# Expert stage of a fused vision-text layer: ranks by pairs of experts, shorter lookahead, last expert's second half in quarters

## The chip, the core and the metric

The kernel runs on one core of one Trainium2 chip. Its engines are TensorE (PE in the profile, its weight loads PEld), VectorE (DVE), ScalarE (ACT), GpSimd (POOL) and SyncE (SP); each runs its own queue of instructions in order, and they wait for one another by semaphores. The metric is the device time of one execution in microseconds (us), lower is better.

## What is computed

128 images are cut into 143 patches and projected to 128 numbers each; a class token and 32 text tokens are joined to them (176 tokens an image, 22528 in all). One layer of single-head attention follows, and then a layer of 8 experts, which is where the change lies. Every expert chooses the 1024 tokens on which its router probability is highest, works on them, and adds its weighted result to their rows:

```python
logits = x_flat @ Wr
probs = jax.nn.softmax(logits, axis=0)
vals, idx = jax.lax.top_k(probs.T, C)
selected = x_flat[idx]
h = jax.nn.gelu(jnp.einsum('ecd,edf->ecf', selected, W1) + b1[:, None, :], approximate=False)
out_e = jnp.einsum('ecf,efd->ecd', h, W2) + b2[:, None, :]
weighted = vals[..., None] * out_e
output = jnp.zeros_like(x_flat).at[idx.reshape(-1)].add(weighted.reshape(-1, Dd))
```

Here `x_flat` is the normalised attention output, D is 128, F is 512, C is 1024, and the softmax runs over all tokens.

## The kernel before

Up to about 720 us a loop over 64 pairs of images does the projection and the attention; it stores the attention output to `out` and its normalised form `xm` to a DRAM buffer, and keeps the router's logits. Then a search finds, for each expert, the probability of its 1024th token (to about 776 us). The change lies in what follows.

**From threshold to rows.** DVE joins the two halves of the threshold (`thr_b`, L1529, L1532) and `compare` marks, for four experts (a group g), which tokens lie at and above it (L1545). PE sums the marks down each column of tokens (`prefixes`, L796), ACT keeps the totals (L1138), PE sums these across columns (`ranks_before_columns`, L807 to L811), and DVE makes of them the rank at which each column begins (`first_ranks`, from L1554). For each pair of experts k, `choose(k)` (L1574, L1578) and PE's `prefix_changes(k)` make a table that ACT keeps (`keep_table`). For each expert e, `columns_begun(e)` (DVE, L1586), `lookup(e)` (PE, L841, 16 products into two banks, one for each half of the 1024 places) and `find_rows(e)` (DVE, L1596 to L1609) give `row`, the numbers of the chosen tokens as 8 chunks of 128. LOOK = 5 experts are looked up before the experts' own work begins; the others inside the loop below.

**The experts' work.** Each expert's 1024 tokens are two halves, n = 2e and 2e + 1. POOL gathers the tokens of `xm` with indirect DMAs, one for each chunk of 128 rows (`gather`, L1750), into a ring of RING = 3 experts. PE turns them (`turn_gathered`, L871), ACT keeps the turned form (L1160, `c_gT`), PE computes the router's logits of the chosen tokens again (`val_logits`, L879) and ACT their exponentials (L1164); `expert_up(n)` (L890) multiplies with W1, ACT applies Gelu (L1175), `expert_down(n)` (L902) multiplies with W2, and DVE's `weigh(n)` (L1642, L1647) adds the bias and multiplies with the probabilities into `y[n % 4]`. Then POOL adds the rows to `out` with indirect DMAs that accumulate, four for each half (`add_rows(n)`, L1760).

The order on each engine is written out by hand. PE takes, for each half n, `expert_up(n)`, at even n the turning of expert n // 2 + 1, `expert_down(n - 1)`, and at even n the `val_logits` of that expert; at odd n comes the next lookup. Only the second half of expert 7 is turned later, at n = 15. POOL first gathers experts 0, 1 and 2, then, for each expert e, gathers expert e + 3 and adds the two halves of expert e. Expert 7's eight gathers stand four ahead of expert 4's adds, two ahead of expert 5's and two ahead of expert 6's. Two experts may have chosen the same token, so `add_rows` of an expert's first half waits until all adds of the expert before have landed (L1758, semaphores `c_sc`). The gather of expert e waits until expert e - 3 has been turned (`c_t`) and until its rows are found (`b_ro`); `weigh` waits for the adds that read its buffer before.

## Time and profile before

| | us |
|---|---|
| median of 3 runs | 1003.22 |
| lowest and highest run | 1002.83, 1004.9 |
| profiled execution, its own time | 1003.29 |
| its span, first to last instruction | 1001.5 |

| engine | busy us | share of the span |
|---|---|---|
| PE | 899.0 | 90% |
| PE weight loads | 850.1 | 85% |
| ACT | 711.9 | 71% |
| POOL | 646.5 | 65% |
| DVE | 646.1 | 65% |

The shares are averages over the main loop, the search and the expert stage; the profiled execution is one of its own, 1.79 us longer than its span. In a row of the timeline the first number is the start and the second the duration, both in us; what stands in brackets is how long the engine was idle before it and what ended that. "issue" is time in which the engine waited for nothing that the profile shows. A row with x8 is eight instructions merged.

### The profile page before, as it was taken

How to read it: one execution, taken by the hardware profiler on the slowest of the kernel's cores; microseconds unless marked ns; L12 is line 12 of the kernel's file. 1: busy time of each engine (PE TensorE's matmuls, PEld its weight loads, DVE VectorE, ACT ScalarE, POOL GpSimd, SP SyncE). 2: the span in 40 equal slices, each digit the busy share in tenths (PEclk: the TensorE clock that was granted, in tenths of full speed). 3: DMA queues.
4: the chain of work that ended last, by engine and by line, in shares of the span. 5: the costliest groups of instructions: out<-in, count | busy, mean ns of one | idle time of the engine just before them, and what ended most of it. 6: DMA issues, size and time to landing. Idle time of an engine off the chain costs nothing.

```text
span 1001.5 us, 25376 instructions
## 1 busy us (share of the span) xinstructions
PE 899.0 (90%) x6911; PEld 850.1 (85%) x6911; DVE 646.1 (65%) x2351; ACT 711.9 (71%) x1691; POOL 646.5 (65%) x768
## 2 busy tenths in 40 slices
PE   7999999999999999999999999999645489997742
PEld 7999999999999999999999999999534367765641
DVE  6777777777777777777777777777667824211100
ACT  4888888888888888888888888887536145543211
POOL 3766776776677677667667767765200378888884
PEclk9999999999999999999999999999955579998956
DMA  7344344334434444443443443346420013333332
GB/s 242 97 125 122 109 120 124 110 108 129 115 109 120 125 109 114 125 111 109 121 125 109 119 123 109 108 130 212 92 54 0 25 51 44 42 40 43 37 38 24
DMA packets 108512, 99.36 MB, mean 99 GB/s; under 512 B 35263, under 2 KB 90047, under 8 KB 108223
## 3 DMA queue, kind: packets, MB, share of 16 engines
q1 hardware_dynamic: 96063, 90.36, 32.0%
q0 software_dynamic: 11264, 8.40, 6.3%
q10 hardware_dynamic: 1152, 0.20, 0.1%
q8 instruction: 16, 0.26, 0.1%
q14 instruction: 17, 0.14, 0.0%
HBM read 70.92 MB, written 27.98 MB: 99 GB/s over the span
## 4 chain that ended last, share of the span: by engine, by line
PE 79%; POOL 9%; DVE 6%; issue 3%; DMA 1%; ACT 1%; SPq 0%; DVEq 0%; ACTq 0%; POOLq 0%
PE bank L396 11%; PE bank L397 11%; PE bank L398 11%; PE bank L624 9%; POOL out L1760 7%; PE bank L569 4%; PE bank L667 4%; PE bank L634 4%; PE bank L659 3%; PE bank L890 3%; PE bank L663 3%; PE bank L902 2%; PE bank L580 2%; PE bank L637 2%; PE bank L645 1%
## 5 line engine op out<-in xcount | busy, mean ns | idle before, releaser
L1674 POOL TENSOR_TENSOR parts<-xs,parts 128x858 fp32r<-128x858 f32 x124 | 250.4, 2019 | 13.5 <-ACT parts L935 13.2
L951 ACT ACTIVATE shared<-bank,bup_s 128x352 f32<-128x352 f32 x256 | 134.7, 551 | 33.1 <-PE bank L398 33.1
L1686 POOL TENSOR_TENSOR rs<-rs,half_s 128x3 f32<-128x3 f32 x128 | 118.7, 928 | 10.0
L396 PE MATMUL bank<-parts 128*128 128x286 f32 x384 | 121.2, 316 | 1.4 <-DVE parts L1211 1.3
L935 ACT CAST parts<-xs 128x858 fp32r<-128x858 f32 x128 | 115.7, 904 | 8.3 <-DMA xs<-in_x 4.4
L1679 POOL TENSOR_TENSOR parts<-shared,parts 128x352 fp32r<-128x352 f32 x64 | 60.9, 951 | 88.5 <-ACT parts L956 88.5
L1750 POOL DMA_INDIRECT xs<-xm_dram,row x64 | 62.9, 983 | 84.5 <-DVE row L1609 65.3
L1760 POOL DMA_INDIRECT out<-lg_y,row x64 | 100.7, 1573 | 21.9 <-issue 18.6
L398 PE MATMUL bank<-parts 128*128 128x286 f32 x384 | 113.5, 296 | 0.0
L397 PE MATMUL bank<-parts 128*128 128x286 f32 x384 | 113.1, 295 | 0.0
L976 ACT ACTIVATE xm<-h,shift,rs 128x128 f32<-128x128 f32 x192 | 94.5, 495 | 15.8 <-POOL shift L1693 15.7
L1684 POOL TENSOR_TENSOR rs<-mv,eps_s 128x3 f32<-128x3 f32 x128 | 25.6, 200 | 123.3 <-DVE mv L1275 123.3
L624 PE MATMUL bank<-we_s,shared 128*128 128x136 f32 x768 | 99.3, 279 | 0.0
L624 PEld LDWEIGHTS bank<-we_s,shared 128*128 128x128 f32 x768 | 96.5, 190 | 0.0
L396 PE MATMUL bank<-xnT_hi,wup_lo 128*128 128x352 f32 x256 | 89.2, 348 | 1.1 <-ACT shared L951 0.7
L397 PE MATMUL bank<-xnT_hi,wup_hi 128*128 128x352 f32 x256 | 83.0, 324 | 0.0
L398 PE MATMUL bank<-xnT_lo,wup_hi 128*128 128x352 f32 x256 | 82.6, 323 | 0.0
L966 ACT ACTIVATE kT<-bank,bkq_s 64x176 f32<-64x176 f32 (+1 forms) x192 | 66.9, 380 | 22.1 <-PE bank L398 21.3
L1642 DVE TENSOR_TENSOR lg_y<-bank,b_s 128x512 f32<-128x512 f32 x16 | 11.1, 692 | 109.8 <-PE bank L902 87.2
L989 ACT ACTIVATE shared<-bank,nmax 128x176 f32<-128x176 f32 x192 | 76.0, 405 | 8.0 <-DVE nmax L1257 6.8
L396 PEld LDWEIGHTS bank<-parts 128*128 128x128 f32 x384 | 72.7, 189 | 1.9 <-DVE parts L1211 1.0
L397 PEld LDWEIGHTS bank<-parts 128*128 128x128 f32 x384 | 72.4, 189 | 0.0
(211 smaller groups left out, 2523.5 us busy)
## 6 DMA issues: line engine op xcount, KB each, us to landing
xs<-in_x SPq DMA_DIRECT2D x128, 429.0 KB, 3.3
w_s<-in_w SPq DMA_DIRECT2D x2, 2048.0 KB
out<-h SPq DMA_DIRECT2D x64, 56.0 KB
xm_dram<-xm SPq DMA_DIRECT2D x64, 56.0 KB
out<-h SPq DMA_DIRECT2D x64, 55.5 KB
xm_dram<-xm SPq DMA_DIRECT2D x64, 55.5 KB
shared<-in_txt SPq DMA_DIRECT2D x64, 32.0 KB, 2.9
out<-h SPq DMA_DIRECT2D x64, 32.0 KB
```

The costliest lines, as they stand in the source:

```text
L396: pe.matmul(to, w_lo, x_hi, start=start, stop=False)
L397: pe.matmul(to, w_hi, x_hi, start=False, stop=False)
L398: return pe.matmul(to, w_hi, x_lo, start=False, stop=stop)
L624: last = pe.matmul(to[:, c * XD:(c + 1) * XD], chunk(hid[:, 2 + m, :], c), we2_s[:, m, :], start=(m == 0), stop=(m == 1))
L935: act.copy(xs_hi[:, part, :], xs[:, par, part, :]).then_inc(s_xh, 1)
L951: act.activation(hid[:, m, 0:2 * TOK], of[:, 0:2 * TOK], ACT.Relu, bias=bup_s[:, m:m + 1]).then_inc(s_ra, 1)
L966: last = act.activation(kT[m * DA:(m + 1) * DA, to:to + n], of[0:DA, first:first + n], ACT.Identity, bias=bkq_s[0:DA, :])
L976: last = act.activation(xm[:, par, c, :], h1[:, par, c, 0:D], ACT.Identity, bias=shift[:, 1, c:c + 1], scale=rs2[:, 1, c:c + 1])
L989: act.activation(prob[:, c, :], scored, ACT.Exp, bias=nmax[:, c:c + 1], accum_out=rsum[:, c:c + 1]).then_inc(s_exp, 1)
L1674: pool.tensor_tensor(xs_lo[:, part, :], xs[:, par, part, :], xs_hi[:, part, :].bitcast(f32), ALU.subtract).then_inc(s_xl, 1)
L1686: pool.tensor_tensor(rs[:, 1, :], rs[:, 0, :], half_s[:, 0:3], ALU.pow).then_inc(s_r[1], 1)
L1760: pool.indirect_dma_start(out=rows_dram, in_=y[:, n % 4, c, :], in_offset=None, out_offset=bass.IndirectOffsetOnAxis(ap=row[:, e, 4 * q + ...
```

## The change

LOOK goes from 5 to 3. `compare`, `prefixes`, `ranks_before_columns`, `keep_totals` and `first_ranks` take a pair of experts k instead of four, and are reordered on PE, ACT and DVE: both compares of group 0 first, then the first pair up to its expert 0's rows. `thr_b` is no longer made; one operation writes `spread`. `lookup` signals each half, `find_rows` can take one half (only expert 0 is done so), and `gather` waits for the rows of each half. In the experts' loop expert e + 1 is turned at odd n (behind expert e's second half's `expert_up`), and lookups come at even n. Expert 7 is three pieces (`piece`): its first half (n = 14), and two quarters of two chunks each (n = 15 and 16), each with its own turning, logits, exponentials, values, up, Gelu, down and weigh. Its gathers stand two ahead of the adds of each of experts 4, 5, 6 and 7. Not shown below: `first_ranks`, `compare` and `keep_totals` with their indices by pairs, the counts of semaphores that follow from the halves, and `expert_up`, `expert_down`, `weigh`, `add_rows`, which take their chunks from `piece(n)`.

```diff
-LOOK = 5
+LOOK = 3
...
+        def piece(n):
+
+            if n < 2 * E - 1:
+                return n // 2, range(4 * (n % 2), 4 * (n % 2) + 4)
+            at = 4 + 2 * (n - 2 * E + 1)
+            return E - 1, range(at, at + 2)
...
-            def prefixes(g):
-
+            def prefixes(k):
+
+                g, m = k // 2, k % 2
                 if g:
                     pe.wait_ge(b_ch, 2)
                 for w, ready in enumerate((b_eq, b_gt)):
-                    for e in range(g * HE, (g + 1) * HE):
+                    for e in range(2 * k, 2 * k + 2):
                         pe.wait_ge(ready, e + 1)
                         for b in range(BLK):
                             at = (e % 2 * BLK + b) * HALF
-                            last = pe.matmul(B[2 * w + e % HE // 2][:, at:at + HALF],
+                            last = pe.matmul(B[2 * w + m][:, at:at + HALF],
                                              gteq[:, w, e, b * 128:(b + 1) * 128], upto_b[:], start=True, stop=True)
-                        if e % 2:
-                            last.then_inc(b_px, 1)
-
-            def ranks_before_columns(g):
-
-                pe.wait_ge(b_to, 4 * g + 4)
-                if g:
+                    last.then_inc(b_px, 1)
+
+            def ranks_before_columns(k):
+
+                pe.wait_ge(b_to, 2 * k + 2)
+                pe.wait_ge(b_fr, k)
...
+                if k >= 2:
                     pe.wait_ge(b_ta, 2)
...
                 if e >= 1:
-                    pe.wait_ge(b_ro, e)
+                    pe.wait_ge(b_ro, 2 * e)
                 if e >= LOOK:
-                    pe.wait_ge(c_ve, e - LOOK + 2)
-                    pe.wait_ge(c_gT, 2 * (e - LOOK + 2))
+                    pe.wait_ge(c_ve, e - LOOK + 1)
+                    pe.wait_ge(c_gT, 2 * (e - LOOK + 1))
                 for c in range(CH):
                     for b in range(BLK):
                         last = pe.matmul(looked_up(e)[c // 4][:, (c % 4) * 96:(c % 4) * 96 + TW],
                                          begun[:, e % 2, b, c * 128:(c + 1) * 128], table[:, e, b, :],
                                          start=(b == 0), stop=(b == BLK - 1))
-                last.then_inc(b_lo, 1)
+                    if c % 4 == 3:
+                        last.then_inc(b_lo, 1)
...
             prefixes(0)
             ranks_before_columns(0)
+            prefixes(1)
             prefix_changes(0)
             lookup(0)
+            ranks_before_columns(1)
             prefix_changes(1)
-            prefixes(1)
-            ranks_before_columns(1)
+            prefixes(2)
+            ranks_before_columns(2)
             lookup(1)
+            prefixes(3)
             prefix_changes(2)
+            ranks_before_columns(3)
             prefix_changes(3)
             for e in range(2, LOOK):
...
+            def turn_quarter(r):
+                pe.wait_ge(c_gq[r], 32)
+                for c in range(2 * r, 2 * r + 2):
+                    last = pe.transpose(B[1][:, c * 128:(c + 1) * 128], g[:, (E - 1) % RING, 4 + c, :], ident_s[:])
+                last.then_inc(c_t, 1)
+
+            def val_logits_of_pieces(chunks, turned):
+                pe.wait_ge(c_gT, turned)
+                pe.wait_ge(c_ve, turned - E - 1)
+                for c in chunks:
+                    last = pe.matmul(B[0][:, c:c + 1], gT[:, (E - 1) % 2, c, :], wr_s[:, E - 1:E],
+                                     start=True, stop=True)
+                last.then_inc(c_v, 1)
...
-                    pe.wait_ge(b_ro, min(e + LOOK - 1, E))
+                    pe.wait_ge(b_ro, 2 * min(e + LOOK, E))
...
             val_logits(0)
-            for n in range(2 * E):
-                ahead = n // 2 + 1 if n % 2 == 0 and n // 2 + 1 < E else None
-                if n == 2 * E - 1:
-                    turn_gathered(E - 1, (1,))
-                    val_logits(E - 1)
+            for n in range(2 * E - 1):
+                e = n // 2
+                expert_up(n)
+                if n % 2 == 0:
+                    if n >= 2:
+                        expert_down(n - 1)
+                    if e + LOOK < E:
+                        lookup(e + LOOK)
+                elif e + 1 < E - 1:
+                    turn_gathered(e + 1)
                     expert_down(n - 1)
-                expert_up(n)
-                if ahead is not None:
-                    turn_gathered(ahead, (0, 1) if ahead < E - 1 else (0,))
-                if 1 <= n < 2 * E - 1:
+                    val_logits(e + 1)
+                else:
                     expert_down(n - 1)
-                if ahead is not None and ahead < E - 1:
-                    val_logits(ahead)
-                if n % 2 == 1 and n // 2 + LOOK < E:
-                    lookup(n // 2 + LOOK)
+                    turn_gathered(E - 1, (0,))
+            turn_quarter(0)
+            val_logits_of_pieces(range(0, 6), 2 * E)
+            expert_down(2 * E - 2)
+            expert_up(2 * E - 1)
             expert_down(2 * E - 1)
+            turn_quarter(1)
+            val_logits_of_pieces(range(6, 8), 2 * E + 1)
+            expert_up(2 * E)
+            expert_down(2 * E)
...
             keep_totals(0)
+            keep_totals(1)
             keep_table(0)
             keep_table(1)
-            keep_totals(1)
+            keep_totals(2)
+            keep_totals(3)
             keep_table(2)
             keep_table(3)
...
+            def keep_quarter(r):
+                act.wait_ge(c_t, 2 * E + r)
+                act.copy(gT[:, (E - 1) % 2, 4 + 2 * r:6 + 2 * r, :],
+                         B[1][:, r * 256:(r + 1) * 256].rearrange("p (c n) -> p c n", c=2)).then_inc(c_gT, 1)
+                act.wait_ge(c_v, E + r)
+                part = slice(0, 6) if r == 0 else slice(6, 8)
+                act.activation(vexp[:, E - 1, part], B[0][:, part], ACT.Exp, bias=ngmax[:, E - 1:E]
+                               ).then_inc(c_ve, 1)
...
+            for n in range(2 * E - 1):
+                gelus(n)
+                if n % 2 == 1 and n // 2 + 1 < E:
                     keep_gT(n // 2 + 1, (0, 1) if n // 2 + 1 < E - 1 else (0,))
-                if n == 2 * E - 2:
-                    keep_gT(E - 1, (1,))
+            for r in range(2):
+                keep_quarter(r)
+                gelus(2 * E - 1 + r)
...
-            dve.scalar_tensor_tensor(out=thr_b[:], in0=thr_i[:, 0:1], scalar=16, in1=thr_i[:, 1:2],
-                                     op0=ALU.logical_shift_left, op1=ALU.bitwise_or).then_inc(b_th, 1)
-            dve.wait_ge(b_th, 2)
-            dve.tensor_copy(spread[:].bitcast(i32), thr_b[:].to_broadcast([128, 128])).then_inc(b_sp, 1)
+            dve.scalar_tensor_tensor(out=spread[:].bitcast(i32), in0=thr_i[:, 0:1].to_broadcast([128, 128]), scalar=16,
+                                     in1=thr_i[:, 1:2].to_broadcast([128, 128]),
+                                     op0=ALU.logical_shift_left, op1=ALU.bitwise_or).then_inc(b_sp, 1)
...
-            def find_rows(e):
-
-                k = e % 2
-                dve.wait_ge(b_lo, e + 1)
-                for q in range(2):
+            def find_rows(e, halves=(0, 1)):
+
+                k, n = e % 2, 2 * e + halves[-1] + 1
+                dve.wait_ge(b_lo, n)
+                for q in halves:
                     looked = looked_up(e)[q][:, 0:384].rearrange("p (c n) -> p c n", c=4)
-                    last = dve.tensor_tensor(slot[:, k, 4 * q:4 * q + 4], number_s[:, 4 * q:4 * q + 4],
-                                             looked[:, :, HALF], ALU.subtract)
-                last.then_inc(b_sl, 1)
-                dve.wait_ge(b_sl, e + 1)
-                for c in range(CH):
-                    at = (c % 4) * 96
-                    last = dve.tensor_scalar(passed[:, c, :], looked_up(e)[c // 4][:, at:at + HALF],
-                                             slot[:, k, c:c + 1], None, ALU.is_le, ALU.add,
-                                             accum_out=place[:, k, c:c + 1])
-                last.then_inc(b_pl, 1)
-                dve.wait_ge(b_pl, e + 1)
-                for q in range(2):
+                    dve.tensor_tensor(slot[:, k, 4 * q:4 * q + 4], number_s[:, 4 * q:4 * q + 4],
+                                      looked[:, :, HALF], ALU.subtract).then_inc(b_sl, 1)
+                dve.wait_ge(b_sl, n)
+                for q in halves:
+                    for c in range(4 * q, 4 * q + 4):
+                        at = (c % 4) * 96
+                        last = dve.tensor_scalar(passed[:, c, :], looked_up(e)[q][:, at:at + HALF],
+                                                 slot[:, k, c:c + 1], None, ALU.is_le, ALU.add,
+                                                 accum_out=place[:, k, c:c + 1])
+                    last.then_inc(b_pl, 1)
...
             compare(0)
+            compare(1)
             first_ranks(0)
             choose(0)
             columns_begun(0)
+            find_rows(0, (0,))
+            find_rows(0, (1,))
+            first_ranks(1)
             choose(1)
             columns_begun(1)
-            find_rows(0)
-            compare(1)
-            first_ranks(1)
+            compare(2)
+            compare(3)
+            first_ranks(2)
             choose(2)
+            columns_begun(2)
+            find_rows(1)
+            first_ranks(3)
             choose(3)
-            for e in range(1, LOOK):
+            for e in range(2, LOOK):
                 columns_begun(e + 1)
                 find_rows(e)
...
+            for n in range(2 * E - 1):
+                e = n // 2
                 if n >= 1:
                     weigh(n - 1)
-                if n % 2 == 0 and n // 2 + 1 < E - 1:
-                    values(n // 2 + 1)
-                if n == 2 * E - 2:
-                    values(E - 1)
-                if n % 2 == 1 and n // 2 + LOOK < E:
-                    find_rows(n // 2 + LOOK)
-                    if n // 2 + LOOK + 1 < E:
-                        columns_begun(n // 2 + LOOK + 1)
+                if n % 2 == 0 and e + LOOK < E:
+                    find_rows(e + LOOK)
+                    if e + LOOK + 1 < E:
+                        columns_begun(e + LOOK + 1)
+                if n % 2 == 1 and e + 1 < E - 1:
+                    values(e + 1)
+            values_of_pieces(0)
+            weigh(2 * E - 2)
             weigh(2 * E - 1)
+            values_of_pieces(1)
+            weigh(2 * E)
...
             for e in range(RING):
                 gather(e)
-            half, quarter = CH // 2, CH // 4
+            quarter = CH // 4
             for e in range(E):
                 if e + RING < E - 1:
                     gather(e + RING)
-                elif e + RING == E - 1:
-                    gather(E - 1, range(half))
-                elif e + RING < E + 2:
-                    at = half + (e + RING - E) * quarter
+                else:
+                    at = (e + RING - E + 1) * quarter
                     gather(E - 1, range(at, at + quarter))
                 add_rows(2 * e)
                 add_rows(2 * e + 1)
+            add_rows(2 * E)
```

## Rows read from the trace of the kernel before

**Rows 1.** the page's part 4: the chain that ended last, by engine

```profile
PE 79%; POOL 9%; DVE 6%; issue 3%; DMA 1%; ACT 1%; SPq 0%; DVEq 0%; ACTq 0%; POOLq 0%
```

**Rows 2.** groups of POOL, 785 to 1002 us: busy, mean ns, idle, its releasers

```profile
L1760 POOL DMA_INDIRECT out<-lg_y,row x64 | 100.7, 1573 | 21.9 <-issue 18.6 <-DMA out<-lg_y,row 2.6 <-DVE lg_y L1647 0.8
L1750 POOL DMA_INDIRECT xs<-xm_dram,row x64 | 62.9, 983 | 84.5 <-DVE row L1609 65.3 <-issue 18.9 <-PE bank L871 0.3
```

**Rows 3.** POOL's timeline from 715 us: start, duration, instruction, [idle before]

```profile
788.97 1.21 POOL L1750 DMA_INDIRECT xs<-xm_dram,row  x1 [65.34 <-DVE row L1609]
...
880.68 1.63 POOL L1760 DMA_INDIRECT out<-lg_y,row  x1 [0.30 <-DVE lg_y L1647]
...
939.55 1.55 POOL L1760 DMA_INDIRECT out<-lg_y,row  x1 [0.30 <-issue]
...
944.01 1.84 POOL L1760 DMA_INDIRECT out<-lg_y,row  x1 [0.30 <-issue]
...
974.93 1.55 POOL L1760 DMA_INDIRECT out<-lg_y,row  x1 [0.30 <-issue]
979.05 1.55 POOL L1760 DMA_INDIRECT out<-lg_y,row  x1 [2.57 <-DMA out<-lg_y,row]
...
992.06 1.55 POOL L1760 DMA_INDIRECT out<-lg_y,row  x1 [0.30 <-issue]
```

**Rows 4.** DVE's timeline, 838 to 985 us

```profile
862.57 0.69 DVE L1647 TENSOR_TENSOR lg_y<-lg_y,val 128x512 f32<-128x512 f32 x1
...
943.66 0.69 DVE L1647 TENSOR_TENSOR lg_y<-lg_y,val 128x512 f32<-128x512 f32 x1
```

**Rows 5.** timeline of all engines, 773 to 795 us

```profile
776.72 0.16 DVE L1529 SCALAR_TENSOR_TENSOR thr_b<-thr_i 128x1 int32<-128x1 int32 x1
...
777.90 2.19 DVE L1545 TENSOR_SCALAR shared<-prb,limit 88x256 bf16<-88x256 f32 x8
...
781.05 0.16 DVE L1554 TENSOR_SCALAR nneed<-bank 128x4 f32<-128x4 f32 x1 [0.96 <-PE bank L811]
...
782.73 0.87 DVE L1586 TENSOR_SCALAR begun<-rank_u,first 128x1024 bf16<-128x1024 uint16 x2
...
784.11 1.38 PE L841 MATMUL bank<-table,begun 128*128 128x90 bf16 x16 [0.55 <-ACT table L1145]
...
787.74 0.23 DVE L1609 SCALAR_TENSOR_TENSOR row<-bank,place 128x4 int32<-128x4 f32 x2
```

**Rows 6.** PE's matmul timeline, 805 to 985 us

```profile
806.40 1.94 PE L871 MATMUL bank<-ident_s,xs 128*128 128x128 f32 x8
...
810.83 3.68 PE L890 MATMUL bank<-numbers,w_s 128*128 128x512 f32 x8
```

**Rows 7.** timeline of all engines, 955 us to the end

```profile
960.56 0.97 POOL L1750 DMA_INDIRECT xs<-xm_dram,row  x1 [0.30 <-issue]
...
963.23 1.09 PE L871 MATMUL bank<-ident_s,xs 128*128 128x128 f32 x4 [15.59 <-DMA xs<-xm_dram,row]
...
964.43 0.59 ACT L1160 COPY numbers<-bank 128x512 f32<-128x512 f32 x1 [19.64 <-PE bank L871]
...
965.07 3.57 PE L879 MATMUL bank<-wr_s,numbers 128*128 128x1 f32 x16 [0.75 <-ACT numbers L1160]
...
974.20 3.60 PE L890 MATMUL bank<-numbers,w_s 128*128 128x512 f32 x8
...
975.30 1.28 ACT L1175 ACT_TABLE_LOAD   x1 [6.35 <-PE bank L890]
...
976.60 2.42 ACT L1175 ACTIVATE shared<-bank,b_s 128x512 f32<-128x512 f32 x4
...
979.07 3.84 PE L902 MATMUL bank<-w_s,shared 128*128 128x128 f32 x32 [1.28 <-ACT shared L1175]
```

**Rows 8.** by stretch: length, busy of PE, PEld, DVE, ACT, POOL, clock, DMA

```profile
830.00:860.00 30.00, 30.00 (x205) 23.51 (x204) 9.28 (x40) 16.74 (x25) 24.37 (x19) 1.00 0.30 41
...
963.00:970.00 7.00, 6.01 (x27) 5.65 (x28) 0.23 (x1) 2.14 (x3) 5.78 (x5) 0.50 0.38 33
```

128 lines of the change are left out of this document (71 added, 57 removed).

## The prediction

> **What bounds the kernel now.** I read the chain that ended last first. Its summary puts 79% on PE and 9% on POOL [rows 1]; that is an average over a main loop of 720 us, and says nothing of the stage that is changed. So I went on to POOL's groups from 785 us to the end [rows 2]: 64 gathers (L1750) of 983 ns and 64 adds (L1760) of 1573 ns, and idle time that is almost all "issue". In POOL's timeline each instruction begins 0.30 us after the one before it; one gather is thus 0.98 + 0.30 = 1.28 us of POOL, one add 1.57 + 0.30 = 1.87, and 64 of each are 202 us. From the first gather (788.97) to the end of the last add (992.06 + 1.55 = 993.61) there are 204.6 us [rows 3]. POOL's queue is therefore full from its first gather to its last add, and the time of the stage is three things: when POOL starts, what it issues, and its few waits. It idles 65.3 us before the first gather, for `row` of L1609 [rows 2]. Its one real wait later is at 979.05: 2.57 us, 2.27 more than the usual gap, for the landing of expert 6's last add, issued at 974.93 [rows 3]. The chain's list leaves PE for POOL at 880.68, after a gap of 0.30: that gap is the usual one, and what it waits for (c_y of half 4) was written by the L1647 at 862.57 [rows 3, 4]. So PE's stretch before 880 in that list is not what sets the end.
>
> **Start of the queue.** Four edits work here. (1) `thr_b` goes: it took 0.16 on DVE, and the combined operation is wider than the copy that it replaces, by some 0.06 (an estimate from L1647's 0.69 for 512 columns [rows 4] against this 0.16 for one); I take -0.1, bounds 0 and -0.16 [rows 5]. (2) Eight compares run before first_ranks as before (2.19 from 777.90), but the first pair of experts needs only the first four. Before, L1554 stood idle 0.96 for PE and ACT behind the eighth [rows 5]; now that path (0.96 behind the fourth) runs beside the other four compares (1.09), so first_ranks follows the eighth directly: -0.95, bounds -0.7 and -0.96. PE's eight prefix products of pair 1 now stand between, but DVE works until 782.8 before PE is needed again. (3) Lookup and rows in halves: from the lookup's start (784.11) to the end of the rows (787.97) went 3.86 [rows 5]: 1.38 for 16 products, then 2.48 for 2 slot, 8 passed and 2 row operations. Half is 0.69 + 1.24, plus some 0.1 of waits that don't halve: 2.05, so -1.8 (bounds -1.3, -1.93). (4) choose(1) and columns_begun(1) move behind find_rows(0); they filled DVE's wait for the lookup and cost the first rows nothing. Sum -2.85, bounds -2.0 and -3.05. The gap from rows to first gather (1.00, 787.97 to 788.97) stays. POOL starts near 786.1.
>
> **Does POOL then run dry?** What was taken out of DVE's order comes later, so the rows of expert 1 are next. After the first half at 785.1: second half 1.4; first_ranks, choose and columns_begun for pair 0's second part 2.55 (781.05 to 782.73 + 0.87); four more compares by two, 2.3; first_ranks and choose again 1.68; begun 0.87 and find_rows 2.48 [rows 5]. That ends at 796.4. Eight gathers last 10.3 us, so POOL wants these rows at 796.4, less 0.3 for issuing: a new gap of +0.3, bounds 0 and 1.0. Expert 2's rows get 10 us more and need about 6.
>
> LOOK falls from 5 to 3, so expert 3's rows are found behind expert_up(0). PE comes to turn_gathered(0) near 800.3 (behind expert 1's rows at 796.4 stand first_ranks and choose, 1.7, the prefix changes, some 0.8, and lookup(2), 1.4); before, turning to the end of expert_up(0) took 806.40 to 814.51 [rows 6], so lookup(3) starts at 808.4 and its rows are there at 812.3. POOL wants them after 24 gathers, at 816.8: cover 4.5. With PE at its lower level all the way (up 7.2, val 3.57 by twice and once the rows at 0.50) they come near 818, a gap of 1.2; I take 0. Later lookups have a whole expert of POOL (25.2 us) before them. Turning expert e+1 half an expert later delays c_t, on which the gather of e+4 waits; that gather is two experts of POOL away: 0.
>
> **The gather order.** Expert 7's gathers go 2, 2, 2, 2 ahead of the adds of experts 4, 5, 6, 7, instead of 4, 2, 2, 0; all 64 remain, all on POOL's queue; SP and ACT issue none here. Moving two from expert 4 to 7 changes no sum, but fills the wait at 979.05: between the last add before and the next with two gathers between there were 4.46 us (939.55 to 944.01) and the usual gap [rows 3], more than the landing took (974.93 to 979.05 less a gap of 0.30, 3.8). So -2.27, bounds -2.0 and -2.27. Another 0.2 is the excess of the two gaps behind L1647 (0.8 together [rows 2]), of which y(1), now earlier, takes none: -0.2, bound 0.
>
> PE's turn_gathered(7, first half) now waits for chunks 2 and 3, gathered one expert later; expert_up(14) and expert_down(13) stand behind it. The pair of gathers ahead of the add at 944.01 comes two gathers (2.6) and the earlier start (2.6) sooner: it is issued from 936.2 and landed by 940.2. Then turning, up, down and DVE (1.1 + 3.6 + 3.8 + 1.4, at the higher level; twice that of PE at the lower) give y(13) between 951 and 959, and POOL wants it after two pairs of gathers and twelve adds, at 963.8: cover 4 at least, cost 0.
>
> **The last quarter.** Take the second gather of the last pair as zero. PE turns 2.67 after it (960.56 to 963.23), 2 chunks 0.55, copy and handover 0.5, 4 of 16 val products 0.9 [rows 7]. The first up product and the Gelu load (975.30, 1.1 after up's start; 1.28 long) end at 7.0; four half-wide Gelus take some 1.6 of the 2.42; 16 of 32 down products 3.57 at the lower level, 1.92 at the higher; two half-wide DVE operations some 0.9 [rows 7, 8]. That is 13.1 at the lower level and about 10.5 at the higher. POOL has one gather and six adds, 12.5, less 0.3: 12.2. A gap of 0 to 0.9; I take +0.3, since before in this stretch both levels occur. The two extra table loads lie inside this chain or behind piece 15's slack. Behind the last add the tail is as before.
>
> The page "DMA: Bandwidth & Descriptors" of the Trainium skill, section on the anatomy of an SWDGE DMA, gives a fixed 2.0 us plus bytes over 436 GB/s: an estimate of 2.15 for 64 KB, against the 2.67 of the rows; by it the last gap would be 0 and the time 0.3 lower.
>
> An add that began at 944.01 took 1.84, beside a DVE product of two SBUF operands at 943.66; the last add took 1.55 [rows 3, 4]. The Trainium skill's "GPSIMD Engine Reference", Key points, says the engine shares its SBUF interfaces with VectorE, in contention with two-input instructions; the trace agrees, it speaks against this change, which has 17 such products instead of 16, and the sum by it is 0.3 more.
>
> **Sum.** -2.85 - 2.27 - 0.2 + 0.3 + 0.3 = -4.7. The profiled run took 1003.29 (span 1001.5 and 1.79 around it), 0.07 above the median of 1003.22: 998.6 by its own time, 998.5 by the median. I forecast 998.6.
>
> **Rivals.** (A) The end moves from POOL to PE: turn_quarter(1) stands behind expert_down(15), and if TensorE stays at its lower level (0.50 at 963 to 970 [rows 8]), PE is 22.6 us behind quarter 2's second gather with down(15) (2.67 + 0.55 + 0.5, val 2.7, down 7.1, up 3.6, Gelus 1.9, down 3.57), while the last quarter could be turned at 17.5 + 2.7 = 20.2. With the 0.9 above the gap is 3.3 instead of 0.3: 1001.6. For it: longer idle stretches of PE. Against: up at 974.20 ran at the higher level after 11 us of work. (B) Slower: PE becomes the bound. Per expert it has 18.5 us at the higher level (up 3.60 and down 3.84 twice, turning 1.1, val 1.8, lookup 0.7), POOL 25.2; below a mean granted clock of 0.73 PE sets the pace. At 0.70 that is 26.4, 1.2 more for each of six experts: 1005.8. Against: 1.00 from 830 to 860 [rows 8], and PE idles only when ahead. The page "TensorE: Matmul & The Clock Gate" of the Trainium skill, Part 1, says activity releases a throttled default; shorter pieces with waits speak for A and B by it. (C) The reorder does not do what it says: the landing is not covered and 2.27 stays: 1000.9.
>
> **How the numbers follow.** Forecast 0.84; A 0.06; B 0.03; C 0.05; others 0.02. Best bounds: -3.05 - 2.27 - 0.2 = -5.5, 997.8; worst: -2.0 - 2.0 + 1.2 + 0.9 = -1.9, 1001.4 (of the gaps before expert 1 and expert 3 the larger, since the one gives time to the other). Runs of before differ by 2 us, so the range is 997.2 to 1001.4. A measurement tells about 0.2%, 2.0 us, from no change: faster 0.88 (forecast and C), same 0.08 (A and the forecast's edge), slower 0.04.
>
> **What would show it.** Right: the first gather near 786.1; no gap of POOL above 1 us from there to its last add; the add behind the last two gathers with the usual 0.30; last add near 987.3. Wrong: a gap before expert 1's or 3's first gather, before the last two adds, or a lookup on PE that POOL waits for. The main loop's end must stay where it was; a shift there is not this change.

## The result and the profile after

| us | before | after |
|---|---|---|
| median of 5 runs side by side | 1004.9 | 999.65 |
| lowest and highest | 1002.83, 1006.63 | 998.41, 1000.73 |
| profiled execution, its own time | 1003.29 | 1000.73 |
| its span | 1001.5 | 998.9 |
| start of the threshold's cast (`thr_i`) to first gather | 12.46 | 9.61 |
| first gather to end of last add | 204.64 | 204.42 |
| end of last add to end of span | 7.89 | 8.26 |

The ratio of the medians is 0.9945 with a 95% interval of 0.993 to 0.9959: faster, by 0.41 to 0.70%. The forecast of 998.6 lies 1.05 below the median and the range holds it. The profiles, though, differ by 2.6 us only where the medians differ by 5.25, and the sum had -4.7: two things have to be explained.

First the profile after. DVE's and POOL's timelines about the start of the queue (start, duration, and in brackets the idle time before and what ended it):

```profile
776.61 0.17 DVE L1583 CAST thr_i<-thr 128x2 int32<-128x2 f32 x1
...
785.06 0.16 DVE L1665 SCALAR_TENSOR_TENSOR row<-bank,place 128x4 int32<-128x4 f32 x1
...
786.22 1.21 POOL L1826 DMA_INDIRECT xs<-xm_dram,row  x1 [62.51 <-DVE row L1665]
...
796.18 0.23 DVE L1665 SCALAR_TENSOR_TENSOR row<-bank,place 128x4 int32<-128x4 f32 x2
...
796.61 0.94 POOL L1826 DMA_INDIRECT xs<-xm_dram,row  x1 [0.31 <-DVE row L1665]
```

The first half of expert 0's rows is ready at 785.22, and POOL starts 1.00 later, as before [rows 3, 5]. Expert 1's rows end at 796.41 and its first gather follows the usual 0.3 after the one before. Then the end of POOL's queue, with the two add rows about the change of the gathers' order:

```profile
973.50 0.98 POOL L1826 DMA_INDIRECT xs<-xm_dram,row  x1 [0.30 <-issue]
974.79 1.62 POOL L1836 DMA_INDIRECT out<-lg_y,row  x1 [0.30 <-issue]
...
984.19 1.55 POOL L1836 DMA_INDIRECT out<-lg_y,row  x1 [0.30 <-issue]
987.23 1.55 POOL L1836 DMA_INDIRECT out<-lg_y,row  x1 [1.48 <-DVE lg_y L1719]
989.09 1.55 POOL L1836 DMA_INDIRECT out<-lg_y,row  x1 [0.31 <-issue]
```

The landing wait of 2.57 [rows 3] is gone: the add at 974.79 has the usual 0.30. In its place stands a gap of 1.48 before the last two adds, for the last quarter's `y`. POOL's groups by line, from 783 us on (busy us, mean ns | idle before and its releasers), answer [rows 2]:

```profile
L1836 POOL DMA_INDIRECT out<-lg_y,row x64 | 101.6, 1588 | 20.7 <-issue 18.9 <-DVE lg_y L1719 1.8
L1826 POOL DMA_INDIRECT xs<-xm_dram,row x64 | 62.9, 983 | 81.7 <-DVE row L1665 62.8 <-issue 18.9
```

The 64 adds take 101.6 instead of 100.7. So the queue became shorter by 2.27 (landing) and 0.15 (the gap before `y`(1)), and longer by 1.18 (the late last quarter) and 0.9 (longer adds): some 0.3 won in all, 0.22 by its two ends. All the rest of the profile pair is the start, -2.85, and small shifts at either end (the search ended 0.10 later, the tail is 0.37 longer).

The last quarter itself, in the timeline of after:

```profile
976.14 0.44 PE L879 MATMUL bank<-ident_s,xs 128*128 128x128 f32 x2 [2.69 <-DMA xs<-xm_dram,row]
...
977.01 1.28 ACT L1215 ACT_TABLE_LOAD   x1
977.05 1.02 PE L886 MATMUL bank<-wr_s,numbers 128*128 128x1 f32 x4 [0.46 <-ACT numbers L1211]
977.93 3.76 PE L920 MATMUL bank<-numbers,w_s 128*128 128x256 f32 x8
...
979.21 1.28 ACT L1225 ACT_TABLE_LOAD   x1 [0.64 <-PE bank L920]
980.50 1.70 ACT L1225 ACTIVATE shared<-bank,b_s 128x256 f32<-128x256 f32 x4
...
982.25 3.78 PE L933 MATMUL bank<-w_s,shared 128*128 128x128 f32 x16 [0.56 <-ACT shared L1225]
...
986.53 0.42 DVE L1719 TENSOR_TENSOR lg_y<-lg_y,val 128x256 f32<-128x256 f32 x1
```

and three stretches of it in the windows (length, busy time of PE, PEld, DVE, ACT and POOL with their instructions, granted clock, DMA share, GB/s):

```profile
972.00:976.00 4.00, 1.46 (x14) 1.26 (x12) 0.85 (x2) 0.00 (x0) 3.21 (x3) 1.00 0.31 49
976.00:982.00 6.00, 5.08 (x14) 3.58 (x14) 0.23 (x1) 4.68 (x8) 5.09 (x4) 0.54 0.35 33
982.00:987.00 5.00, 3.78 (x16) 3.49 (x16) 0.85 (x2) 0.20 (x1) 3.14 (x3) 0.53 0.43 39
```

PE has worked 1.46 of the four us before, and from 976 on its granted clock is near the lower of its two levels (1.2 and 2.4 GHz). `y` is ready at 986.95, 10.81 behind the start of the turning. The two pairs of rows below, from the timeline, show a longer add and a longer gather: each begins while L1719, DVE's product of two operands, is running.

```profile
852.09 0.69 DVE L1719 TENSOR_TENSOR lg_y<-lg_y,val 128x512 f32<-128x512 f32 x1
852.20 2.07 POOL L1836 DMA_INDIRECT out<-lg_y,row  x1 [0.30 <-issue]
...
870.00 0.69 DVE L1719 TENSOR_TENSOR lg_y<-lg_y,val 128x512 f32<-128x512 f32 x1
870.23 1.28 POOL L1826 DMA_INDIRECT xs<-xm_dram,row  x1 [0.30 <-issue]
```

### The profile page after: what moved, and what is told of

It reads as the page before. It is cut to its first block, busy times and chain, and to the rows that moved or that the text cites. A ratio compares the mean times of both kernels' runs of the same rounds, so it can differ in the third digit from the quotient of the medians.

```text
span 998.9 us, 25442 instructions
## 1 busy us (share of the span) xinstructions
PE 900.0 (90%) x6929; PEld 852.2 (85%) x6929; DVE 648.0 (65%) x2361; ACT 715.2 (72%) x1699; POOL 647.6 (65%) x768
## 4 chain that ended last, share of the span: by engine, by line
PE 74%; POOL 12%; DVE 6%; issue 5%; DMA 1%; ACT 1%; SPq 0%; DVEq 0%; ACTq 0%; POOLq 0%
PE bank L396 11%; PE bank L397 11%; PE bank L398 11%; POOL out L1836 9%; PE bank L633 9%; PE bank L578 4%; PE bank L676 4%; PE bank L643 4%; PE bank L668 3%; PE bank L672 3%; POOL xs L1826 2%; PE bank L589 2%; PE bank L646 2%; PE bank L654 1%; PE bank L761 1%
## 5 line engine op out<-in xcount | busy, mean ns | idle before, releaser
L1836 POOL DMA_INDIRECT out<-lg_y,row x64 | 101.6, 1588 | 20.7 <-issue 18.9
L1714 DVE TENSOR_TENSOR lg_y<-bank,b_s 128x512 f32<-128x512 f32 (+1 forms) x17 | 11.2, 659 | 122.3 <-PE bank L933 66.8
```

What stands on the lines that cost most here:

```text
L1836: pool.indirect_dma_start(out=rows_dram, in_=y[:, n % 4, i, :], in_offset=None, out_offset=bass.IndirectOffsetOnAxis(ap=row[:, e, c:c + 1] ...
```

## The experiments

Each is an edit of the changed kernel unless it says otherwise; `...` in a diff marks lines that are left out. All profiles in one table, in us: from the threshold's cast to the first gather, from there to the end of the last add, both together, the idle time before the last two adds, PE's `val_logits`, up and down of the last quarter, and the time from the start of its turning to the end of its `y`.

| kernel | to first gather | queue | both | last gap | val + up + down | turning to `y` |
|---|---|---|---|---|---|---|
| before | 12.46 | 204.64 | 217.10 | | | |
| a0_before_again | 12.45 | 206.59 | 219.04 | | | |
| b1_look4 | 12.47 | 203.88 | 216.35 | | | |
| after | 9.61 | 204.42 | 214.03 | 1.48 | 1.02 + 3.76 + 3.78 | 10.81 |
| a1_after_again | 9.61 | 203.69 | 213.30 | 1.41 | 1.01 + 3.76 + 3.78 | 10.80 |
| e1_halves | 9.59 | 203.83 | 213.42 | | | |
| e2_rows_whole | 11.19 | 203.15 | 214.34 | 0.31 | 1.02 + 3.76 + 2.05 | 9.32 |
| e3_ranks_behind | 10.22 | 202.15 | 212.37 | 0.42 | 0.61 + 3.20 + 3.68 | 9.95 |
| e4_gelu_first | 9.59 | 202.16 | 211.75 | 0.30 | 0.85 + 3.20 + 3.78 | 9.37 |
| e5_spin | 9.60 | 202.96 | 212.56 | 0.30 | 0.61 + 1.97 + 2.05 | 8.33 |
| e6_look5 | 9.62 | 207.36 | 216.98 | 1.39 | | 10.81 |
| e7_one_input | 9.61 | 201.32 | 210.93 | 0.55 | 0.61 + 3.17 + 3.69 | 10.02 |
| e8_early_gather | 8.91 | 204.11 | 213.02 | 1.35 | 1.01 + 3.76 + 3.78 | 10.80 |
| e9_all | 8.92 | 201.44 | 210.36 | 0.30 | 0.85 + 2.88 + 3.78 | 9.23 |

The threshold itself was ready at 776.5 to 779.3, over code that is the same in all of them; so part of a run's spread lies ahead of the stage, and the columns above leave it out.

### The quarters, and why the last one is late

**e1_halves** puts expert 7's second half back in one piece, and keeps all else (not shown: `piece`, and what follows from it on ACT, DVE and POOL):

```diff
...
-            turn_quarter(0)
-            val_logits_of_pieces(range(0, 6), 2 * E)
+            turn_gathered(E - 1, (1,))
+            val_logits(E - 1)
             expert_down(2 * E - 2)
             expert_up(2 * E - 1)
             expert_down(2 * E - 1)
-            turn_quarter(1)
-            val_logits_of_pieces(range(6, 8), 2 * E + 1)
-            expert_up(2 * E)
-            expert_down(2 * E)
...
+                elif e + RING == E - 1:
+                    gather(E - 1, range(2 * quarter))
-                    at = (e + RING - E + 1) * quarter
+                    at = (e + RING - E + 2) * quarter
...
```

> The changed kernel with expert 7's second half gathered, turned and worked on whole again (gathers 4, 2, 2, 0; two halves, no quarters); start and loop order as changed. Theory (POOL's queue sets the end, each wait of it counts one to one): first gather at 786.2 as after the change; the wait for expert 6's landing is back before the first add of expert 7 (2.57 instead of 0.30), the wait before the last two adds (1.48) is gone: last add ends 1.1 us later than after the change, near 991.7, time +1.1. Rival (the quarters won nothing, the gain was the start alone): last add ends where it does after the change, 990.6, or earlier.

Median of 6 runs 1000.77, ratio to before 0.9961 (0.9946 to 0.9976). The landing wait is back, and no add is late at the end:

```profile
976.39 1.55 POOL L1826 DMA_INDIRECT out<-lg_y,row  x1 [2.44 <-DMA out<-lg_y,row]
```

It costs 2.14 over the usual gap, where the changed kernel pays 1.1 to 1.2 before its last two adds; its adds, with other products beside them, are shorter (mean 1571 ns), and its whole queue lasts 203.83, between the two profiles of the changed kernel (203.69, 204.42). From cast to last add it takes 213.42, between the changed kernel's 213.30 and 214.03: in the profiles the quarters win nothing. By the medians (1000.77 against 999.65 and 999.86) they are worth some 1 us, but the intervals overlap. So a gain of the part of the change that was to bring 2.27 isn't shown.

**e4_gelu_first** changes the order inside the last quarter: PE does the up products before the logits, ACT the Gelus before the exponentials.

```diff
             turn_quarter(1)
-            val_logits_of_pieces(range(6, 8), 2 * E + 1)
             expert_up(2 * E)
+            val_logits_of_pieces(range(6, 8), 2 * E + 1)
             expert_down(2 * E)
...
-            for r in range(2):
-                keep_quarter(r)
-                gelus(2 * E - 1 + r)
+            keep_quarter(0)
+            exps_of_pieces(0)
+            gelus(2 * E - 1)
+            keep_quarter(1)
+            gelus(2 * E)
+            exps_of_pieces(1)
```

> Last quarter reordered: up behind its turning at once, the Gelus straight behind the copy with the table that is still loaded, val products and Exp behind them. Theory (TensorE's lower level makes the last quarter late: 8 up products took 3.76 and 16 down products 3.78 at a granted clock of 0.53): the two table loads lay beside PE's work, so only some 0.4 to 0.6 is won: idle before the last two adds 0.9 to 1.1 instead of 1.48, time -0.5. Rival (the two table loads of 1.28 make it late): the idle falls to the usual 0.30, time -1.2.

Median of 6 runs 999.26, ratio 0.9938 (0.9924 to 0.9952). The gap is the usual 0.30, as the rival said, and not the 0.9 to 1.1 of the theory. Two things closed it. The clock in the same stretch was higher than in after (0.66 and 0.72 instead of 0.54 and 0.53), and up took 3.20 instead of 3.76. And ACT is through with the last Gelu 4.62 behind the turning; in e3_ranks_behind below, where up also took 3.20, this is 5.31. So by these two profiles the order is worth 0.7 of the chain, and the rest of the 1.44 between 10.81 and 9.37 is the clock. Why the clock was higher here, and whether the order has a part in that, isn't shown.

**e5_spin** has the changed kernel's own order again, logits before up, and gives PE idle products of ones, whose results nobody reads, in its waits about the last quarter (each of them is two instructions in the timeline):

```diff
+            def spin(products, bank):
+                for n in range(products):
+                    pe.matmul(B[bank][:, 0:128], ones_s[:], ones_s[:], start=True, stop=True)
+
             expert_down(2 * E - 1)
+            spin(10, 5)
             turn_quarter(1)
+            spin(2, 5)
             val_logits_of_pieces(range(6, 8), 2 * E + 1)
             expert_up(2 * E)
+            spin(7, 1)
             expert_down(2 * E)
```

> PE is given idle products (10 behind down of piece 15, 2 behind the last turning, 7 behind the last up, each 128 columns, into free banks) so that it has no long pause in the last quarter; everything else as changed. Theory (the lower level makes the last quarter late): the granted clock stays near 1.0 from 971 to 985, 8 up products take 1.9 instead of 3.76, 16 down products 2.0 instead of 3.78, the idle before the last two adds falls to 0.30, last add ends near 989.5, time -1.2. Rival (table loads make it late): the idle stays at 1.2 or more; and if the idle products stand in the way, it grows.

Its PE timeline and the window of the same stretch:

```profile
974.28 2.40 PE L963 MATMUL bank<-ones_s 128*128 128x128 f32 x20
...
978.43 1.97 PE L920 MATMUL bank<-numbers,w_s 128*128 128x256 f32 x8
...
982.41 2.05 PE L933 MATMUL bank<-w_s,shared 128*128 128x128 f32 x16 [0.46 <-ACT shared L1232]
```

```profile
976.00:982.00 6.00, 5.56 (x39) 4.78 (x37) 0.23 (x1) 4.41 (x8) 5.08 (x4) 1.00 0.32 35
```

At the higher level up is 1.97 instead of 3.76 and down 2.05 instead of 3.78; `y` ends 8.33 behind the turning instead of 10.81, and the gap is the usual 0.30, although ACT's two table loads stand where they were. The table agrees over the seven other profiles that have the changed kernel's order: where the chain from turning to `y` is 10.80 or 10.81 the gap is 1.35 to 1.48, at 9.95 and 10.02 it is 0.42 and 0.55, at 9.32 it is 0.31. The time to the first Gelu is 3.73 or 3.74 in e3_ranks_behind, e5_spin and e7_one_input, where ACT's two loads follow without a wait, and 4.36 in after, where the second load waits 0.64 for the first up product. So the two loads set a floor of 3.73 to the time up to the first Gelu, and it is the clock level that makes the last quarter late; e4_gelu_first shows that a shorter chain on ACT can make up for a part of it. The median of e5_spin is 999.91 (ratio 0.9949, 0.9932 to 0.9965), no better than the changed kernel's: a gain of 1.2 seen in a trace, in runs that differ by 3.7 among themselves, isn't shown by the median.

### The start

**e2_rows_whole** finds expert 0's rows in one call, so that its first gather waits for both halves as before:

```diff
-            find_rows(0, (0,))
-            find_rows(0, (1,))
+            find_rows(0)
```

> Rows of expert 0 found in one call for both halves again; all else as changed. Theory (POOL's start counts one to one, and the half rows were worth 1.7): first gather at 787.9 instead of 786.2, no new gap before expert 1's gathers, last add ends 1.6 to 1.7 later, near 992.3. Rival (POOL's start is made up for later, because the end is set by PE's last quarter): first gather at 787.9, but last add within 0.3 of 990.6.

One run, 1002.67. The first gather comes 11.19 behind the cast, 1.58 later:

```profile
789.45 1.26 POOL L1825 DMA_INDIRECT xs<-xm_dram,row  x1 [64.25 <-DVE row L1665]
```

So the halves are worth 1.58 at the start (taken 1.8, bounds 1.3 and 1.93). At its end PE's clock had come back, down took 2.05 and the gap is 0.31, although its logits and up were as slow as in after. So from cast to last add it takes 214.34, only 0.31 and 1.04 more than the changed kernel's two profiles: that a later start counts one to one at the end, which the theory expected, this run doesn't show.

**e3_ranks_behind** puts the ranks of the first pair behind the prefix products of the second on PE:

```diff
             prefixes(0)
-            ranks_before_columns(0)
             prefixes(1)
+            ranks_before_columns(0)
```

> On PE the ranks of the first pair stand behind the prefix products of the second pair; all else as changed. Theory (the earlier start is worth what the steps say: some 0.9 of it comes from the first pair's ranks running beside the second pair's compares): from the cast of the threshold to the first gather 10.5 instead of 9.6, the queue behind it unchanged. Rival (PE has slack there, and the half rows made the whole gain): 9.6 to 9.8.

One run, 999.8.

```profile
787.64 1.21 POOL L1826 DMA_INDIRECT xs<-xm_dram,row  x1 [63.19 <-DVE row L1665]
```

The first gather comes 10.22 behind the cast, 0.61 later, between the 0.9 of the theory and the 0 to 0.2 of the rival: two thirds of the 0.95 that the sum gave to this overlap hang on this place in PE's queue. The queue behind it is shorter than in after, by 1.06 in the last gap among others, so the end, from the cast, isn't later but 1.66 and 0.93 sooner than in the two profiles of the changed kernel. With 1.58 for the halves, 1.27 is left of 2.85 for the pairs and `thr_b` together, where the sum had 1.05.

**e8_early_gather** lets POOL gather 128 times row 0 of `xm` to a buffer that nobody reads, before it waits for the first rows (not shown: the two buffers, their semaphores and a wait at the end):

```diff
...
+            pool.memset(first_row[:], 0).then_inc(c_fr, 1)
+            pool.wait_ge(c_fr, 1)
+            pool.indirect_dma_start(out=nowhere[:], out_offset=None, in_=xm_dram,
+                                    in_offset=bass.IndirectOffsetOnAxis(ap=first_row[:], axis=0)).then_inc(c_nw, 16)
             for e in range(RING):
                 gather(e)
...
```

> POOL issues one more gather (row 0 to a tile that nobody reads) ahead of its wait for the first rows; all else as changed. Theory (the 1.00 from the rows to the first gather, where later waits end after 0.28, and the first gather's 1.21 instead of 0.95 belong to POOL's first indirect DMA after a long pause): if what is first is paid early, the first gather starts 0.3 to 0.4 behind the rows, from the cast to the first gather 8.9 to 9.0 instead of 9.6, and it takes 0.95 to 1.0. Rival (the 1.00 is what it costs POOL to come back from the wait itself, after tens of us): 9.6 and 1.21 again.

One run, 1001.18. POOL's first real gather and the first of expert 1:

```profile
786.80 0.96 POOL L1830 DMA_INDIRECT xs<-xm_dram,row  x1 [45.93 <-DVE row L1669]
...
797.53 0.94 POOL L1830 DMA_INDIRECT xs<-xm_dram,row  x1 [0.89 <-DVE row L1669]
```

The first gather takes 0.96 instead of 1.21, and comes 8.91 behind the cast instead of 9.61, so its end is 0.95 sooner. But POOL then waits 0.59 over the usual gap for expert 1's rows, and its first gather comes 19.64 behind the cast instead of 20.00: of 0.95 won, 0.36 stays. Whoever makes the start earlier still has to take expert 1's rows along.

### The lookahead, and the missing microseconds

The medians differ by more than the profiles. **a0_before_again** is the kernel before, word for word, and **a1_after_again** the changed kernel, with no edit.

> The kernel before once more, for a second profile. The profiles so far put the integer cast of the threshold (the op ahead of the combined one) between 776.5 and 778.3, though nothing before it differs. Theory (what the runs of one kernel differ by lies ahead of the expert stage, where the change does not reach): from that cast to the first gather 12.4 to 12.5 again, POOL's queue from the first gather to the end of the last add 204.6 within 0.6, whatever the time of the run. Rival (the expert stage of before is itself sometimes slower, and the change takes that away): queue over 205.5 with another wait than the one of 2.57.

One run, 1006.29, span 1004.5. POOL's waits that the given profile of before doesn't have, then PE's rows and the window that answer to [rows 6]:

```profile
831.91 1.63 POOL L1760 DMA_INDIRECT out<-lg_y,row  x1 [1.33 <-DVE lg_y L1647]
...
840.52 1.55 POOL L1760 DMA_INDIRECT out<-lg_y,row  x1 [1.39 <-DVE lg_y L1647]
...
810.25 3.58 PE L879 MATMUL bank<-wr_s,numbers 128*128 128x1 f32 x16 [0.67 <-ACT numbers L1160]
813.69 5.69 PE L890 MATMUL bank<-numbers,w_s 128*128 128x512 f32 x8
```

```profile
808.00:815.00 7.00, 6.33 (x26) 5.41 (x25) 2.48 (x21) 2.29 (x4) 5.17 (x7) 0.50 0.17 48
```

My theory, that the queue would stay within 0.6 of the given profile's, falls: the stage of before is not the same from run to run. Expert 0's logits take 3.58 here and up 5.69, against 1.95 and 3.68 in the given profile, where the granted clock of the same stretch was 0.93 and not 0.50. `y`(0) and `y`(1) come too late for POOL, and the queue lasts 206.59, 1.95 more. Why the level differs between two runs of one kernel isn't shown. The search ended 1.22 later too. The given profile had escaped this narrowly, by rows of it that the prediction didn't read:

```profile
809.02 1.95 PE L879 MATMUL bank<-wr_s,numbers 128*128 128x1 f32 x16 [0.68 <-ACT numbers L1160]
...
827.76 0.69 DVE L1647 TENSOR_TENSOR lg_y<-lg_y,val 128x512 f32<-128x512 f32 x1
...
829.65 1.65 POOL L1760 DMA_INDIRECT out<-lg_y,row  x1 [0.30 <-issue]
```

`y`(0) was ready at 828.45, 1.2 before POOL's add. In after the add begins at 826.83, and `y`(0) is ready at 817.98, a cover of 8.8:

```profile
817.29 0.69 DVE L1719 TENSOR_TENSOR lg_y<-lg_y,val 128x512 f32<-128x512 f32 x1
```

> The changed kernel once more. Theory: from the cast of the threshold to the first gather 9.6 again; the idle before the last two adds lies between 0.30 and 1.5, by the level that TensorE's clock happens to have in the last quarter; the queue from the first gather to the end of the last add 203.0 to 204.5. Time as before, 999 to 1001, 0.5% below the kernel before. Rival (the gap of 1.48 belongs to the order, not to the level of the clock): 1.4 to 1.5 again with the products at any level.

Median of 6 runs 999.86, the ratio again 0.9945 (0.9926 to 0.9965). The first gather is again 9.61 behind the cast, the gap before the last two adds again 1.41; up of expert 0 took 5.38, and no add waited for it.

**e6_look5** sets the lookahead back and keeps everything else.

```diff
-LOOK = 3
+LOOK = 5
```

> LOOK back at 5, all else as changed: rows of experts 3 and 4 are found ahead of the first turning, so the experts' work on PE begins some 8 us later. Theory (LOOK costs nothing and wins nothing: the first y, ready at 818.0 in the changed kernel, has 8.6 us of cover before the first add at 826.8): idle before the first add 0.30 to 0.9, all later ones as changed. Rival (the shorter lookahead is part of the gain, since POOL now comes to the first add earlier): first add waits 1 us or more, and the queue becomes longer by that.

One run, 1005.48. POOL's timeline, PE's and DVE's:

```profile
832.26 1.62 POOL L1836 DMA_INDIRECT out<-lg_y,row  x1 [4.02 <-DVE lg_y L1719]
...
841.05 1.56 POOL L1836 DMA_INDIRECT out<-lg_y,row  x1 [1.56 <-DVE lg_y L1719]
...
812.23 3.58 PE L909 MATMUL bank<-wr_s,numbers 128*128 128x1 f32 x16 [0.68 <-ACT numbers L1202]
815.67 6.25 PE L920 MATMUL bank<-numbers,w_s 128*128 128x512 f32 x8
...
831.29 0.69 DVE L1719 TENSOR_TENSOR lg_y<-lg_y,val 128x512 f32<-128x512 f32 x1
```

POOL starts 9.62 behind the cast and then loses all of it: 4.02 and 1.56 of waiting before the first two halves' adds, a queue of 207.36, and 216.98 from cast to last add, as in the given profile of before. PE is at its lower level here, so the fair partner is a0_before_again: there these two waits cost 2.12 over the usual gap, here 4.98, and the difference of 2.86 matches the 2.83 by which POOL starts sooner. The 2.06 by which this run is still shorter than that one (219.04) lie further on in the queue, where the landing wait of 2.46 is gone and the last gap of 1.39 has come. My theory of 0.3 to 0.9 falls. PE turns expert 0 behind two more lookups, each of which waits 2.63 for the rows before it.

**b1_look4** is the other side: the kernel before with one step less.

```diff
-LOOK = 5
+LOOK = 4
```

> The kernel before with LOOK 4 instead of 5 and nothing else: one lookup less ahead of the first turning, so expert 0's first y comes some 4 us earlier. In the second profile of before POOL waited 1.33 and 1.39 before the first adds of expert 0's halves, since PE's val products took 3.58 and the first up 5.69 at the lower level; in the first profile these were 1.95 and 3.68 and it did not wait. Theory (the kernel before is short of cover there, and pays 2 us in most runs): no gap above 0.45 before these two adds at either level, and the median 1.0 to 2.0 below that of before, with less spread. Rival (the spread of before comes from the main loop and its end): median within 0.5 of before.

Median of 12 runs 1003.23 against 1005.6 of before beside it (17 runs), ratio 0.9979 (0.9965 to 0.9994).

```profile
805.47 3.57 PE L879 MATMUL bank<-wr_s,numbers 128*128 128x1 f32 x16 [0.67 <-ACT numbers L1160]
808.90 5.68 PE L890 MATMUL bank<-numbers,w_s 128*128 128x512 f32 x8
...
826.14 0.69 DVE L1647 TENSOR_TENSOR lg_y<-lg_y,val 128x512 f32<-128x512 f32 x1
829.83 1.83 POOL L1760 DMA_INDIRECT out<-lg_y,row  x1 [0.30 <-issue]
```

PE is as slow here as in a0_before_again (3.57 and 5.68), yet `y`(0) is ready at 826.83, 3.0 before its add, and POOL's only long wait is the landing. One constant alone is worth about 2.1 to 2.4 us, by the ratio (whose interval allows 0.6 to 3.5) and by the medians. It is a cover, not a cost: it saves the waits of a0_before_again. That it does nothing where PE runs at the higher level is argued from the given profile, which has no such wait; no profile of this edit at that level is there.

### The longer adds

**e7_one_input** replaces the product with two operands in SBUF by one operation for each chunk, whose factor is one number a partition:

```diff
-                dve.tensor_tensor(y[:, n % 4, 0:m], y[:, n % 4, 0:m],
-                                  val[:, e, chunks[0]:chunks[-1] + 1].unsqueeze(2).to_broadcast([128, m, D]),
-                                  ALU.mult).then_inc(c_y, 1)
+                for i, c in enumerate(chunks):
+                    last = dve.tensor_scalar(y[:, n % 4, i], y[:, n % 4, i], val[:, e, c:c + 1], None, ALU.mult)
+                last.then_inc(c_y, 1)
```

> weigh's second operation (y times val, two SBUF operands) as four operations of one SBUF operand with a scalar for each row; all else as changed. Theory (the adds of 1.73 to 2.07 are those that begin beside that product of two SBUF operands): no add above 1.66 is left, the mean falls from 1588 to 1570 ns, the queue is 0.9 to 1.1 shorter, as far as the late last quarter allows. Rival (any DVE work beside an add makes it longer, or this form contends too): adds above 1.7 remain, mean 1580 or more.

One run, 1000.31, with the threshold 2.7 later than in after. An add beside the new form, and POOL's groups:

```profile
856.54 1.57 POOL L1836 DMA_INDIRECT out<-lg_y,row  x1 [0.30 <-issue]
...
856.71 1.01 DVE L1720 TENSOR_SCALAR lg_y<-lg_y,val 128x128 f32<-128x128 f32 x4
```

```profile
L1836 POOL DMA_INDIRECT out<-lg_y,row x64 | 100.5, 1571 | 19.7 <-issue 19.2 <-DVE lg_y L1720 0.5
L1826 POOL DMA_INDIRECT xs<-xm_dram,row x64 | 61.8, 966 | 81.7 <-DVE row L1665 63.1 <-issue 18.3 <-PE bank L901 0.3
```

No add is longer than 1.66, whenever it begins beside L1720. Adds and gathers together take 2.2 less than in after, for DVE operations that are 0.2 to 0.4 longer in all. "GPSIMD Engine Reference" of the Trainium skill, Key points, has the engine share its SBUF interfaces with VectorE, in contention with its two-input instructions; the trace agrees, with adds of 1.73 to 2.07 beside the two-input product in after and none above 1.66 here.

**e9_all** joins e4_gelu_first, e7_one_input and e8_early_gather; the edits are those shown.

> The Gelus before Exp in the last quarter, weigh's product with one SBUF operand and the early gather together, on the changed kernel. Theory (POOL's queue sets the end, and each of the three is a stretch of that queue): idle before the last two adds 0.30, adds' mean about 1570 ns, queue 201 to 202 us, time 1.2 to 2.5 below the changed kernel, 997.5 to 998.7. Rival (POOL's DMAs are then held up elsewhere): queue 203 or more, time within 0.8 of the changed kernel.

Median of 6 runs 997.04 (996.41 to 998.79), ratio to before 0.9916 (0.9898 to 0.9934).

```profile
798.00 0.94 POOL L1835 DMA_INDIRECT xs<-xm_dram,row  x1 [0.90 <-DVE row L1674]
```

```profile
L1845 POOL DMA_INDIRECT out<-lg_y,row x64 | 100.6, 1572 | 19.5 <-issue 19.5
```

The first fence is POOL's timeline at expert 1's first gather, the second its group of adds. Not one add waits for more than the usual gap. From cast to last add it takes 210.36, 2.9 to 3.7 less than the changed kernel, and its median is 2.6 to 2.8 lower, a little more than the 1.2 to 2.5 expected, though the intervals of the two ratios still overlap (0.9930 and 0.9934). It has the lowest median of all.

## Why the prediction was right, and where it was not

**What bounds the stage: right.** POOL's queue ends last in every profile, and what starts it sooner and takes its waits away is seen in the time (the change itself, e9_all). For single terms this is less clear: in e2_rows_whole and e3_ranks_behind a later start is hidden by a shorter gap at the end.

**Start of the queue: right in sum, by luck in part, since errors inside cancel.** -2.85 was taken and -2.85 measured, the first gather at 786.22 for 786.1. Of its terms the halves were too large by 0.2 (1.58, e2_rows_whole) and the others too small by as much. Expert 1's rows came at 796.4 as worked out, and the gap of 0.3 that was taken for it is 0, its lower bound. e8_early_gather shows how near this is: of what is won at the start alone, little stays.

**The gather order: right by itself.** The wait of 2.57 is gone, and comes back in e1_halves. The 0.2 of the gap before `y`(1) also came (0.15).

**The last quarter: the value taken was wrong, and its bound a little short.** +0.3 was taken from 0 to 0.9; it is 1.1 to 1.2 in the two profiles of the changed kernel. The chain itself was right up to the first Gelu: 7.0 behind the second gather's start by the prediction, 973.50 to 980.50 in after. Behind it the Gelus took 1.75 to the first down product for 1.6, down 3.78 for 3.57, and `y` was ready 13.45 behind that gather for 13.1; POOL was free at 12.24 for 12.2. The larger error is the choice between the levels: since both occur in this stretch of before [rows 8], a value between them was taken, while the lower one holds to the end of this quarter. In e3_ranks_behind and e7_one_input, where the level was mixed, the gap is 0.12 and 0.25 over the usual: there the +0.3 holds.

**Products beside adds: left out of the sum, and there.** The prediction had the row of 1.84, and named 0.3 more beside its sum, for one product more. The adds took 0.9 more, and not because of that one: what counts is whether a product is running when POOL's instruction begins. Over the twelve profiles with the 128x512 product, an add that begins 0.11 to 0.46 behind the product's start takes 1.66 to 2.07, mostly the longer the sooner it begins; one in which the product begins later takes 1.55 to 1.63. So the cost is one of phase, and moves with everything else: the two profiles of the changed kernel have means of 1588 and 1587 ns, e1_halves, with such products too, 1571.

**The lookahead: the step that failed.** "LOOK falls from 5 to 3" was weighed as a risk alone, and put at 0. The prediction looked for covers that the change could take away (rows of expert 3: cover 4.5 forecast, and no wait came) and not for those that the kernel before lacked. `y`(0) of before has 1.2 us of cover at the higher level and none at the lower. And the earlier start needs `y`(0) earlier by the same amount: with LOOK = 5 and PE at the lower level the 2.83 of it are lost again in waits for `y` (e6_look5, one run). So the two parts of the change are not two terms of a sum: LOOK = 3 is what makes the start count.

**The sum.** That the forecast of 998.6 lies so near 999.65 is luck: the one number hides two errors of opposite sign. Against the profile of before, the queue brought 0.22 where 1.87 was expected of it (2.27 and 0.2 won, 0.3 and 0.3 lost), and 0.5 went at its two ends. Against the kernel before as it mostly runs, about 2 us more were to be won than that profile showed; the start of 2.85 and the difference of the two kernels' queues in the second profiles (206.59 and 203.69) give 5.75, beside 5.25 and 5.6 by the medians. That rests on two profiles of each kernel; in how many runs before has these waits is not measured, only that 29 of its 39 runs beside e1_halves, a1_after_again and b1_look4 took over 1005.

**The rivals.** C (the landing not covered) is refuted. B (PE sets the pace) isn't seen: in the two profiles of the changed kernel no add before the last two waits for `y`. A named the right place, the end on PE at the lower level, and priced the gap at 3.3; it is 1.48, since down(15) ran at the higher level before it.

## What to carry to other kernels

Where one queue sets the time, list for each of its waits the cover that it has, also where it doesn't wait: a cover of 1 us on an engine whose clock changes can be a wait in the next run, and then the profile in hand is the lucky one. An earlier start is worth only as much as the second producer in the chain comes earlier too. And a last piece made smaller shortens the chain behind it by less when the engine that works on it is left idle in front of it: here to 10.81, and to 8.33 when it was kept busy.

## What the runs showed of the hardware that was not expected

- What lay ahead of the fall of the clock in after is PE busy for 1.46 of 4 us, with a wait of 2.69 behind it; in e5_spin, with PE busy for 3.61 of the same 4, the granted clock stayed at 1.00. In e8_early_gather PE was busy for 2.01 of them, and it fell as well (0.60 from 976 to 982).
- The first indirect gather of the kernel took 1.21 and began 1.00 behind its rows; with one early gather to nowhere ahead, which itself took 1.31, it took 0.96 and began 0.28 behind them, though 46 us of pause lay between. So a pause of that length doesn't cost it; what is left is being the first.
- An add that begins while a 128x512 product of two SBUF operands runs on DVE took 1.73 to 2.07 in after instead of 1.55 to 1.63, a gather 1.16 to 1.28 instead of 0.95; beside four 128x128 operations with one such operand (e7_one_input) an add took 1.55 to 1.66. DVE's 0.69 for the product didn't change.
- It isn't the two operands alone: beside `columns_begun` (128x1024, bf16 from uint16, one SBUF operand) a gather took 1.15 and 1.20 in after, and an add 1.82 in a1_after_again.
